# Pairwise bilinear products: storing a tile of the output with one DMA of 41600-byte rows in place of three pieces

### What is the reference?

```python
def _L0_rec_ref(x, W, b):
    _I, _J = np.triu_indices(FIELD_SIZE, k=1)
    v_i = x[:, i_idx, :]
    v_j = x[:, j_idx, :]
    t = jnp.einsum('bpd,ped->bpe', v_i, W) + b[None, :, :]
    return t * v_j
```

### What was edited?

Tiles 2 to 14 are stored by one DMA of all 25 fields, issued after the last unit, where three were issued after units 5, 9 and 10. There is one chunk in place of three, for all tiles, so a multiply of tile t waits for every store of tile t-2. The small stores of tiles 0, 1 and 15 keep their sizes.

```diff
-    STORES = [(5, 4, 15), (9, 0, 4), (10, 15, F - 1)]
+    STORES = [(10, 0, F - 1)]
     LAST = [(2, 7, 12), (4, 5, 7), (4, 12, 14), (5, 4, 5), (5, 14, 15), (7, 2, 4), (9, 0, 2), (9, 15, 17), (10, 17, F - 1)]
     FIRST = [(0, 8, 9), (0, 10, 11), (1, 7, 8), (1, 11, 12), (2, 9, 10)] + LAST[1:]
-    CHUNKS = [(4, 15), (0, 4), (15, F - 1)]
+    CHUNKS = [(0, F - 1)]
     chunk_of = {i: c for c, (lo, hi) in enumerate(CHUNKS) for i in range(lo, hi)}
```

### Where does the old version spend its time?

The page is one execution under the profiler, slowest core; times in us unless marked ns, Lnnn a source line. Parts: engine busy times, 40 slices in busy tenths (PEclk is TensorE's granted clock), DMA queues, the critical chain, the costliest instruction groups (busy, mean ns, idle before and its releaser), DMA issues.

```text
span 258.7 us, 3887 instructions
## 1 busy us (share of the span) xinstructions
PE 214.0 (83%) x1308; PEld 171.7 (66%) x1308; DVE 168.7 (65%) x328; ACT 142.0 (55%) x235; POOL 188.6 (73%) x164
## 2 busy tenths in 40 slices
PE   8685759999999999999898989898989898994000
PEld 3564547777777777878786868686868686873000
DVE  4697934685867677777676767685858576776000
ACT  3785344665657575757566666666666666441000
POOL 5059483989897979797979798988989898747000
PEclk9777986999999999999999999999999999998555
DMA  6999456895999999999999999999999999999971
GB/s 259 345 410 348 188 241 206 344 411 194 420 357 444 416 424 421 450 404 428 421 447 408 417 429 418 422 426 409 425 419 424 424 424 422 427 426 423 414 324 46
DMA packets 13751, 97.68 MB, mean 378 GB/s; under 512 B 1957, under 2 KB 2597, under 8 KB 9765
## 3 DMA queue, kind: packets, MB, share of 16 engines
q1 hardware_dynamic: 13461, 97.15, 91.5%
q10 hardware_dynamic: 272, 0.31, 0.3%
HBM read 12.18 MB, written 85.20 MB: 376 GB/s over the span
## 4 chain that ended last, share of the span: by engine, by line
PE 49%; POOL 23%; issue 8%; ACT 8%; DMA 2%; POOLq 1%; DVE 0%; ACTq 0%
PE slot L465 22%; PE slot L457 18%; POOL out_sb L237 11%; PE turned L449 9%; POOL x_parts L227 8%; ACT t_sb L303 6%; POOL W_stack L219 3%; DMA out_sb<-in_L_rec_W_dram 2%; ACT W_stack L276 1%; POOLq L106 1%; ACT x_stack L295 1%; DVE x_parts L364 0%; ACT x_parts L287 0%; ACTq L268 0%; POOLq L236 0%
## 5 line engine op out<-in xcount | busy, mean ns | idle before, releaser
L379 DVE TENSOR_TENSOR out_sb<-slot,x_sb 128x544 f32<-128x544 f32 (+19 forms) x308 | 154.0, 555 | 63.7 <-PE slot L465 59.6
L465 PE MATMUL slot<-W_stack,x_stack 128*128 128x512 f32 (+15 forms) x560 | 143.8, 368 | 3.5 <-POOL W_stack L219 3.5
L237 POOL TENSOR_TENSOR out_sb<-t_sb,x_sb 128x768 f32<-128x768 f32 (+2 forms) x92 | 116.4, 1287 | 36.0 <-ACT t_sb L303 35.9
L449 PE MATMUL turned<-ident_r,x_parts 128*128 128x128 f32 x400 | 108.6, 341 | 16.2 <-POOL x_parts L227 9.9
L457 PE MATMUL slot<-bias_rows,ones 128*128 128x512 bf16 x336 | 115.9, 394 | 1.1 <-DVE out_sb L379 0.8
L465 PEld LDWEIGHTS slot<-W_stack,x_stack 128*128 128x128 f32 x560 | 99.6, 197 | 15.9 <-issue 4.2
L449 PEld LDWEIGHTS turned<-ident_r,x_parts 128*128 128x128 f32 x400 | 79.9, 205 | 23.6 <-ACT x_stack L295 17.1
L295 ACT ACTIVATE x_stack<-turned 128x512 fp32r<-128x512 f32 (+1 forms) x112 | 59.8, 551 | 63.8 <-PE turned L449 63.8
L227 POOL TENSOR_TENSOR x_parts<-x_sb,x_parts 128x448 fp32r<-128x448 f32 (+2 forms) x60 | 62.3, 1050 | 11.7 <-ACT x_parts L287 11.6
L303 ACT ACTIVATE t_sb<-slot 128x1024 f32<-128x1024 f32 x46 | 47.2, 1025 | 25.3 <-PE slot L465 23.4
L457 PEld LDWEIGHTS slot<-bias_rows,ones 128*128 128x128 bf16 x336 | 32.3, 98 | 20.7 <-DVE out_sb L379 2.1
(11 more groups left out here) (13 smaller groups left out, 3.9 us busy)
## 6 DMA issues: line engine op xcount, KB each, us to landing
out_dram<-out_sb SPq DMA_DIRECT2D x13, 2816.0 KB, 14.2
out_dram<-out_sb SPq DMA_DIRECT2D x13, 1504.0 KB, 14.3
out_dram<-out_sb SPq DMA_DIRECT2D x13, 880.0 KB, 16.1
x_sb<-in_r_x_dram SPq DMA_DIRECT2D x16, 416.0 KB, 12.3
out_dram<-out_sb SPq DMA_DIRECT2D x2, 1280.0 KB, 7.9
out_dram<-out_sb SPq DMA_DIRECT2D x3, 784.0 KB, 4.1
out_dram<-out_sb SPq DMA_DIRECT2D x3, 720.0 KB, 4.4
out_dram<-out_sb SPq DMA_DIRECT2D x3, 624.0 KB, 4.8
```

What stands on the lines that cost most here:

```text
L237: last = nc.gpsimd.tensor_tensor(out_sb[t % 2][:, a:a + w], t_sb[n % 2][:, at:at + w], x_sb[t % RING][:, i + 1:F, :].rearrange("p f d -> p ...
L379: last = nc.vector.tensor_tensor(out_sb[t % 2][:, a:a + w], slot[(t * NU + u) % SLOTS][:, at:at + w], x_sb[t % RING][:, i + 1:F, :].rearra ...
L449: done = nc.tensor.matmul(turned[j % T_BANKS][:, at:at + P], x_parts[t % 2][:, i, :, :].rearrange("p r d -> p (r d)"), ident_r[:, :], star ...
L465: done = nc.tensor.matmul(slot[(t * NU + u) % SLOTS][:, a:z], x_stack[t % 2][:, place[i] * P:(place[i] + 1) * P], W_stack[:, unit_at[u] + ...
```

### How fast was the old version?

| What | Value |
|---|---|
| time, median of 3 | 261.36 us |
| the profiled execution's own time | 260.4 us |
| its span | 258.7 us |
| PE busy | 214.0 us, 83% |
| POOL busy | 188.6 us, 73% |
| DVE busy | 168.7 us, 65% |
| ACT busy | 142.0 us, 55% |
| DMA, data moved | 97.68 MB, mean 378 GB/s |
| written to HBM, read from it | 85.20 MB, 12.18 MB |
| 13 stores of 2816 KB (fields 4 to 14), issue to landing | 14.2 us |
| 13 stores of 1504 KB (fields 0 to 3) | 14.3 us |
| 13 stores of 880 KB (fields 15 to 24) | 16.1 us |
| 3 stores of 784 KB | 4.1 us |
| 16 loads of x, 416 KB each | 12.3 us |

### What was expected?

The prediction took the DMA queues to set the pace where the change acts. It summed 261.4 us before, 3.2 for the later start and 1.5 for starved queues to 266.1 us, range 262.8 to 271.5.

### What happened to the run time?

Slower: a run takes 1.4% more time than it did.

With one store per tile the kernel takes 264.31 us (263.57 to 265.14, 4 runs) against 260.93 us for the kernel before in the same comparison: 1.014 times as long, 95% interval 1.0103 to 1.0177, or +3.4 us. That is clear of the noise, though under 2%. The profiled execution took 264.68 us, its span is 263.0 us against 258.7.

The account below looks back on a forecast made before the run.

Parts of the forecast that it names:

- a backlog builds up: From tile 2 on: moving a tile takes 13.6 us at 423 GB/s, a little over the 13.25 us between tiles.
- the idle stretch ahead of tile 2: Queues mostly idle from 60 to 64.5 us; this stretch would grow by 3.7 us, as the single store waits for the last multiply.
- The start: Tile 2's first store leaves 3.7 us later, small gaps of about 0.5 us close: +3.2 us.
- small gaps of tile 2: Small gaps within tile 2, about 0.5 us in all, would close and offset part of the later start.
- The buffer's return: Output buffer reuse: a store needs 14.8 us but has 13.4; VectorE waits, and starved queues cost 1.5 us in all.
- The strongest doubt: Stores with 41600-byte rows lift the DMA rate, giving 263 us, or 260 with twice the gain; faster 0.06, same 0.07.

### Why was the prediction right, and where its sum was off?

**The main cause.** The kernel is slower because the first store of the first three-piece tile, tile 2, leaves 3.7 us later, at a moment when the DMA queues have run empty, and nothing behind it makes that up. The kernel before with tile 2 alone stored late took 264.42 us against 261.13, +3.3 us. The whole change, on 13 tiles, took 264.31 against 260.93, +3.4 us. The same single stores on tiles 8 to 14 only, with the pieces kept for tiles 2 to 7, took 259.96 against 261.13: nothing lost. The pauses in the traces say the same. The time after 60 us in which none of the 16 DMA engines moves a store or a load is 2.1 us in the kernel before and 6.4 with one store per tile. It is 5.8 with tile 2 alone late, and 2.5 with the pieces kept for tiles 2 to 7.

**Direction and main mechanism: right.** The prediction said that the DMA queues set the pace from tile 2 on, that a backlog builds up, and that the idle stretch ahead of tile 2 grows by the 3.7 us between the issue of the first piece and the end of the last multiply. Forecast was 266.1 us in a range of 262.8 to 271.5; the kernel took 264.31. The loss was put at +4.7 us and came out at +3.4; 0.4 us of the distance between 266.1 and 264.31 is that the kernel before itself had a median of 260.93 in the comparison, not the 261.36 that the sum started from.

**The start: 3.2 us forecast, 3.3 measured** (the kernel before with tile 2 alone stored late). In the profile the store of tile 2 moved from 63.39 to 67.83 us, of which 0.65 us is an earlier difference between the two executions. The 0.5 us that small gaps of tile 2 were to give back can't be told apart in any run.

**The buffer's return: 1.5 us forecast, nothing measured on the end.** This is the term that was mis-sized: 261.4 + 3.2 without it is 264.6. Its first half held: VectorE waits for stores 12 times, 23.2 us in all, nearly 2 us a time, and the queues do starve (413 GB/s from 82 to 231 us, not 423). But the step from a starved queue to a later end was wrong, because it took the 16 DMA engines for one. In the kernel before they drift apart: the first engine to land needs 13.3 us per tile and the last 13.9 (from tile 2's landings at 77.7 and 78.1 us to tile 14's at 237.0 and 245.3), and the kernel ends with the last one. Its final 8 us ran with a share of 0.35 and then 0.08 of the engines. With one store per tile all of them take 13.9 us per tile, since each buffer waits for the last engine: the quick ones idle in the middle instead of at the end, and the last one takes as long as it did. Averaged over the engines the change adds about 5 us of idle time from 82 to 240 us (158 us at a share of 0.98 in place of 1.01) and takes between 5 and 6 away after 240 us.

That it is the wait for the last engine which keeps them together is shown by the kernel before with one chunk in place of three and nothing else changed: the landings of tile 14's last piece spread over 3.4 us in place of 8.3, VectorE waited 16.6 us for stores, and the time was 0.9999 of before (0.9973 to 1.0026). The Trainium skill, page "DMA: Bandwidth & Descriptors", section "Why a DMA increments its semaphore by 16 and not by 1", says that a DMA runs on up to 16 engines that finish independently, and only the full 16 mean that all has landed. The traces agree: 0.4 us between first and last at tile 2, 8.3 at tile 14.

**The backlog decides what a late store costs.** With tile 2 alone put back to early pieces and the rest single, the kernel took 263.49 us against 260.86, still 1.0116 times as long: its queues ran through tile 2 by 80 us and stood at a share of 0.03 from 80 to 82 us, because tile 3's store was issued at 81.8. All 16 engines together stood idle for 4.6 us after 60 us, 2.5 more than in the kernel before, and the loss is 2.6. With tiles 2 to 7 in early pieces and the rest single, tile 8's store started at 147.7 us, before the last engine's landing of tile 7 at 149.0.

**The strongest doubt, that long rows move faster and pay for it: not confirmed.** The prediction read the rate of short rows, 416 GB/s against 423, from 231 to 245 us; over half the bytes of that window still belong to the stores in three pieces. From 240 to 250 us, where over nine tenths belong to the small stores, it is 405 GB/s at a share of 1.00. A row of 41600 bytes takes 1538 ns in the typical case, its three pieces 836 + 451 + 267 = 1554, 1% more. But the last row of an engine's share is often slow where a load of x stands behind the store: in the stores of tiles 2, 6 and 9 each engine's first seven rows took 1538 to 1581 ns in the mean and the eighth some 2300. So over 13 tiles the packets came to 164.3 us per engine against 164.4 before. Where all three pieces left late, the kernel took 268.17 us against 261.13, so one store is better than three at the same late moment, by over 3 us. 2.5 us of that is packet time; a pause of all engines at 224.1 us, 1.5 us long, is as large as the rest, but no run singles it out.

**What stays open.** Which DMA engines are the slow ones, and why, the trace doesn't tell, as its packets carry no engine. The Trainium skill, page "DMA: Bandwidth & Descriptors", section "Latency and other measured facts", calls two of the 16 engines usually slower and guesses at a cause tied to DMAs issued by GpSimd. Here all stores come from SyncE and the drift is there all the same. The last engine isn't quite without a pause after the change: all 16 stand idle together for 0.3 us at 124.9 and for 0.2 at 167.5. Yet its 12 tiles took 166.4 us, against 167.2 before. So its packets took less time than before, by at least as much as the pauses, for a reason that no run shows.

The Trainium skill, page "DMA: Bandwidth & Descriptors", section "Rules for kernel authors", advises to coalesce small transfers, under 64 KB being mostly overhead. The pieces merged here had 880 KB and more, and against early pieces the merge gained no packet time (164.3 us per engine against 164.4).

### What carries over to other kernels?

Where the output is bound by DMA, find the moment at which the queues run full for good, and guard what is issued just before it: here 3.7 us of delay for the first large store cost 3.3 us at the end, while a like delay of seven stores behind a backlog cost nothing. Don't read a cost from the waits of a compute engine or from the mean DMA share alone; look at the last window, and at the first and the last landing of a store, to see which of the 16 engines' time is the end's. Splitting the stores of the first six full tiles and merging only the later ones keeps the time here (259.96 us against 261.13).

### What did the hardware show that was not expected?

- The 16 DMA engines, which move 128 rows of each store between them, drift apart by some 0.65 us per tile when nothing holds them back: 0.4 us at tile 2, 8.3 us twelve tiles later.
- The last row that an engine moves of a store is slow in some stores and not in others. In the store that began on idle queues at 68.7 us, the first seven rows of 41600 bytes took 1538 to 1577 ns in the mean over the engines and the eighth 2316; in the next store, which followed without a pause, the eighth took 1621. In the stores of tiles 12 to 14, behind which no load of x stands, no round took over 1578, though two of them also began after a pause of most engines.
- The start of the program differs by up to two microseconds between executions, for a reason that lies ahead of the change: tile 1's first store was issued at 45.59 us in one, 46.24 in another, and 44.92 and 46.94 in two more, and tile 2's first piece at 63.39, 63.45, 62.74 and 64.74 us in four kernels with the same early stores.
